# Moving ScalarE's rounding copies for the receptance product to the end of the step, and one copy ahead of the last square

## What was changed

In ScalarE's list, the four `left_hi` copies numbered 3 to 6, which stood among the squares of the step that uses them, now stand at the end of the step before, behind copies 0 to 2. `copy_first` stands ahead of the last `square` and not behind it. No other engine's list, buffer or semaphore is altered.

```diff
                 if has(n):
                     relu(s, n, 0)
                     square(s, n, 0)
-                    left_hi(s, n, 3)
                     square_hi(s, n, 0)
...
                 if has(n):
-                    left_hi(s, n, 4)
                     square_hi(s, n, 1)
                     relu(s, n, 2)
                     square(s, n, 2)
-                    left_hi(s, n, 5)
-                    left_hi(s, n, 6)
                     square_hi(s, n, 2)
                     relu(s, n, 3)
+                    copy_first(s)
                     square(s, n, 3)
-                    copy_first(s)
                 if has(n + 1):
                     transposed(s + 1, n + 1, 0)
...
                     mixed_hi(s + 1, n + 1, 3)
-                    for i in range(3):
+                    for i in range(7):
                         left_hi(s + 1, n + 1, i)
```

## What the kernel has to compute

```python
xn = layernorm(x)
x_prev = concat([zeros, xn[:, :-1]], axis=1)            # the token before
xr = mu_r * xn + (1 - mu_r) * x_prev
xk = mu_k * xn + (1 - mu_k) * x_prev
r = sigmoid(xr @ W_r.T)                                  # "receptance"
k_act = square(relu(xk @ W_k.T))
x = x + tanh(g_ffn) * r * (k_act @ W_v.T)
```

## The kernel as it stood

| what | before |
|---|---|
| time, median of 3 | 3591.72 us (3590.52 to 3591.91) |
| the profiled execution | 3596.28 us, span 3594.4 us |
| busy over the span: TensorE (PE) | 3456.2 us, 96% |
| VectorE (DVE) | 2712.4 us, 75% |
| ScalarE (ACT) | 2625.2 us, 73% |
| GpSimd (POOL) | 1906.4 us, 53% |
| TensorE busy in 2600 to 3500 us (channel mix) | 880.99 of 900 us, granted clock 1.00 |
| ScalarE busy in the same stretch | 588.15 us |
| VectorE busy in the same stretch | 663.28 us |

### Its profile

The page is one execution under the profiler, slowest core; times in us unless marked ns, Lnnn a source line. Parts: engine busy times, 40 slices in busy tenths (PEclk is TensorE's granted clock), DMA queues, the critical chain, the costliest instruction groups (busy, mean ns, idle before and its releaser), DMA issues. The chain is left out here.

```text
span 3594.4 us, 87772 instructions
## 1 busy us (share of the span) xinstructions
PE 3456.2 (96%) x28948; PEld 2930.2 (82%) x28948; DVE 2712.4 (75%) x5995; ACT 2625.2 (73%) x4556; POOL 1906.4 (53%) x1706
## 2 busy tenths in 40 slices
PE   5999999999999999999999999986999999999999
PEld 4788888888888888888888888865888888888888
DVE  6787777777777878777777778766777777777776
ACT  2777877878777788778787877875666666666664
POOL 2677776767676777777676767670212121212121
PEclk9999999999999999999999999988999999999999
DMA  4434444444444353444444444421111111111120
GB/s 131 132 117 142 121 137 123 136 123 132 131 123 140 113 146 116 142 118 139 124 134 125 129 134 119 128 95 65 54 64 61 56 70 47 70 47 70 47 70 36
DMA packets 412462, 377.94 MB, mean 105 GB/s; under 512 B 31857, under 2 KB 326897, under 8 KB 412402
## 3 DMA queue, kind: packets, MB, share of 16 engines
q1 hardware_dynamic: 412402, 377.16, 35.1%
HBM read 242.30 MB, written 134.22 MB: 105 GB/s over the span
## 5 line engine op out<-in xcount | busy, mean ns | idle before, releaser
L435 POOL TENSOR_TENSOR probs_lo<-probs,probs_hi 128x512 f16<-128x512 f32 x1024 | 1182.6, 1163 | 589.1 <-ACT probs L507 588.9
L500 ACT ACTIVATE probs_hi<-bank,exp_scale 128x512 f16<-128x512 f32 x1024 | 703.5, 687 | 247.3 <-PE bank L915 234.3
L507 ACT ACTIVATE probs<-bank,exp_scale 128x512 f32<-128x512 f32 x1024 | 706.6, 690 | 79.9 <-POOL probs_lo L435 79.9
L815 DVE TENSOR_REDUCE row_max<-bank 128x2 f32<-128x512 f32 x1024 | 666.2, 681 | 15.7 <-PE bank L956 12.9
L1310 POOL TENSOR_TENSOR tanh_r<-tanh_r,y_sb 128x512 f32<-128x512 f32 x128 | 174.0, 1390 | 867.1 <-DVE tanh_r L1539 867.1
L956 PE MATMUL bank<-k_stack,q_stack 96*128 96x256 f16 x2048 | 397.8, 276 | 7.0 <-DVE row_max L815 4.6
L915 PE MATMUL bank<-q_stack,k_stack 97*128 97x256 f16 x2048 | 394.1, 273 | 2.4 <-DMA q_stack<-max_row 1.4
L937 PE MATMUL bank<-v_sb,probs_hi 128*128 128x65 f16 x2048 | 320.4, 196 | 38.5 <-POOL probs_lo L435 25.5
L937 PEld LDWEIGHTS bank<-v_sb,probs_hi 128*128 128x128 f16 x2048 | 197.2, 96 | 174.5 <-issue 82.3
L986 PE MATMUL bank<-ctx_hi,wk_hi 128*128 128x256 f32 x1024 | 311.1, 304 | 12.3 <-POOL ctx_lo L444 10.5
L986 PE MATMUL bank<-xn_hi,wq_hi 128*128 128x256 f32 x1024 | 310.9, 304 | 0.1
(11 more groups left out here) (178 smaller groups left out, 11009.3 us busy)
## 6 DMA issues: line engine op xcount, KB each, us to landing
k_stack<-parts_dram SPq DMA_DIRECT2D x384, 128.0 KB, 2.8
q_stack<-parts_dram SPq DMA_DIRECT2D x384, 128.0 KB, 2.8
ctx_raw<-in_ctx_t SPq DMA_DIRECT2D x64, 512.0 KB, 4.4
x_sb<-in_x SPq DMA_DIRECT2D x128, 256.0 KB, 3.1
parts_dram<-parts_k SPq DMA_DIRECT2D x128, 256.0 KB, 3.1
parts_dram<-parts_q SPq DMA_DIRECT2D x128, 256.0 KB, 2.5
res<-in_x SPq DMA_DIRECT2D x128, 256.0 KB, 2.8
x_dram<-res SPq DMA_DIRECT2D x128, 256.0 KB, 2.9
```

Source lines behind the costliest of these rows:

```text
L435: nc.gpsimd.tensor_tensor(probs_lo[u % HALVES][:, :, :], probs[u % 2][:, :, :], probs_hi[u % HALVES][:, :, :], ALU.subtract).then_inc(prob ...
L500: nc.scalar.activation(probs_hi[u % HALVES][:, :, :].rearrange("p a t -> p (a t)"), st_bank[u % 2][:, :], ACT.Exp, scale=exp_scale[:, n % ...
L507: nc.scalar.activation(probs[u % 2][:, :, :].rearrange("p a t -> p (a t)"), st_bank[u % 2][:, :], ACT.Exp, scale=exp_scale[:, n % 2:n % 2 ...
L815: nc.vector.tensor_reduce(row_max[:, u, :], s_bank[u % 2][:, :].rearrange("p (j t) -> p j t", j=T), AX.X, ALU.max).then_inc(max_ready, 1)
```

## On the chip

Run time went down by 1.1%.

| what | before | after |
|---|---|---|
| time, median of 4 runs each, same chip | 3591.81 us (3590.52 to 3595.69) | 3552.58 us (3550.52 to 3554.51) |
| ratio, 95% interval | | 0.9885 (0.9873 to 0.9897) |
| span of the profiled execution | 3594.4 us | 3549.2 us |
| one step of the channel mix, TensorE start to start, median | 35.3 us | 34.1 us |

The kernel is 39.2 us faster by the medians, 41 us by the ratio. Of TensorE's two waits one is gone and the other is left in a single step. First the windows of the kernel after for 2550 to 3500 us, a stretch of channel-mix steps: busy us (and instructions) of each engine, granted clock, DMA share, GB/s. In the kernel before, the same stretch had 930.28 us of TensorE and 621.14 us of ScalarE.

The account below looks back on a forecast made before the run. TensorE was taken to set the channel mix's pace, busy 881 of 900 us; 25.2 us of idle time plus 10 us of extra stop cost gave up to 35 us, a little taken off: 3560 us, range 3552 to 3574.

Parts of the forecast that it names:

- both waits would vanish: TensorE's receptance stops at product 6 (VectorE's lower half) and product 2 (ScalarE's first-block copy) both go; 25.2 us idle.
- four more copies fit at the step's end: Four ScalarE copies, about 0.53 us each, fit before its 8.5 us wait for the keys, some 6 us to spare.
- the forecast of several us: VectorE's lower half for product 6 would be ready several us ahead of the product.
- as soon as product 1 is done: ScalarE's first-block copy would start at about 3005.0, not 3006.98, and end near 3005.6; product 2 near 3006.5.
- the way to a slower kernel that was named: ScalarE stands at the copy until product 1 is done, delaying a later product 0.5 us in 30 steps: 3607 us; slower 0.04.
- 25 us of idle time: TensorE's idle time at the stops before products 6 and 2, 14.8 and 10.4 us, 25.2 us in total, is saved.
- 10 us for what a stop costs beyond it: TensorE loses 0.49 us per stop where 0.33 us shows; the extra 0.16 us at 61 stops is 10 us.
- about 3 us off: A little taken off for a wait possibly reappearing at the joins behind; product 3 has only some 0.3 us of slack.
- the 35 us of the sum: TensorE's two stops together: 25.2 us idle plus 10 us beyond it, so up to 35 us gained.
- One step of the argument: On ScalarE, four copies of about 0.53 us each leave the crowded stretch, letting the first-block copy start earlier.
- one copy's 0.52 us would all but close it: Product 6, copies 5 and 6 back: copy 5 ends near 0.5 us earlier, stop at most 0.15 us, 3551 to 3557 us.

## Looking back

### Why the prediction had the cause right and the gain too small

The main cause of the outcome: TensorE paced the channel mix and stopped twice in each step, once for a lower half of a left factor (ahead of product 6), late because ScalarE made its upper half, copy 5, among the squares of the same step, and once for ScalarE's copy of the first block product (ahead of product 2). Each stop cost 0.60 us, though only about 0.35 us of it was shown as idle; the change removed both. TensorE's timeline gives 1.30 us less per step by the means (1.20 us by the medians; the stop at product 6 was longer in the first step, 2.8 us of idle time), 40 us in 31 steps, and the kernel got 39.2 us faster by the medians. Moving the upper halves alone took 34 us off, moving the copy alone 16 us. The two parts overlap, since the earlier upper halves bring the copy forward as well, by 1.0 us in the step.

That both waits would vanish, and that four more copies fit at the step's end, was right. TensorE's wait for the lower half went from 14.8 us to none and the one for the copy from 10.4 to 1.3 us; ScalarE's wait for the keys shrank from 8.5 to 6.1 us in a step and stayed a wait; the lower half for product 6 was ready 5.4 us ahead, as the forecast of several us had it. The copy was to start as soon as product 1 is done. It started directly behind the relu, 0.71 us behind the start of product 1's last matmul, and was still over 0.68 us before product 2. So ScalarE did not stand still at it, and the way to a slower kernel that was named (the later blocks pushed back by half a microsecond) did not arise: no wait is shown at the copy but in the last step.

The gain was forecast at 32 us, 3560 us in a range from 3552 to 3574: 25 us of idle time, 10 us for what a stop costs beyond it, and about 3 us off. The measured median lies at that range's very edge, and the measured ratio, put on the first time of before (3591.72 us), gives 3550.4 us, below it. Two terms of the sum were mis-sized, both to the same side:

- The price of a stop beyond its idle time was taken as 0.16 us at both stops, read at the one ahead of product 2 alone, as the distance from the last start before it to the first behind it. It measured 0.24 to 0.25 us: 0.60 us less per stage where the idle rows show 0.36 and 0.35 us. Over 61 stops the 0.08 us is 5 us, the whole difference between the 35 us of the sum and the 40 us found. Why the reading was short differs between the two stops.
  At product 2 the second matmul was left out. The weight load of the first one starts 0.03 us ahead of it, and not 0.11 us ahead as in the running product, and the next matmul starts 0.20 us later instead of 0.12.
  At product 6 the distance was not read at all. Transposes stand in front of it, and a product behind transposes starts with such a slow pair of matmuls (0.20 to 0.22 us apart) without a stop as well. From the first transpose to the product it was 0.96 us, and at the next transposes of the same step, where nothing is waited for, 0.35 us: 0.60 us lost where 0.36 us is shown, in the kernel before:

```profile
3004.71 0.60 PE L1668 MATMUL bank<-eye_sb,xn_f 128*128 128x128 f32 x4
3005.67 0.39 PE L1649 MATMUL bank<-fr_hi,mr_hi 128*128 128x256 f32 x1 [0.36 <-DVE mr_lo L1502]
...
3009.20 0.60 PE L1668 MATMUL bank<-eye_sb,xn_f 128*128 128x128 f32 x4
3009.55 0.36 PE L1649 MATMUL bank<-fr_hi,mr_hi 128*128 128x256 f32 x1
```

  The weight loads of the kernel before around the stop at product 2, where the first matmul of the product starts at 3007.70 us and the next at 3007.90:

```profile
3006.98 0.19 PEld L1649 LDWEIGHTS bank<-fr_hi,mr_lo 128*128 128x128 f32 x1
3007.67 0.19 PEld L1649 LDWEIGHTS bank<-fr_hi,mr_hi 128*128 128x128 f32 x1 [0.51 <-issue]
3007.78 0.19 PEld L1649 LDWEIGHTS bank<-fr_lo,mr_hi 128*128 128x128 f32 x1
```

- About 3 us was taken off for a wait that might appear anew at the joins behind. With the copy moved alone that wait did appear, at the join that frees product 3's bank, and cost 0.12 us a step, 3.7 us in all. With all four upper halves moved too it did not: the stage took 2.93 us as before. The lower halves that VectorE had made late in the step are then made early, and its joins come in time; with copies 5 and 6 put back the wait was there again, at 3.04 us.

One step of the argument did not hold, though the forecast did not hang on it: that the copies' leaving makes ScalarE earlier by their 0.53 us each. All four of them, 2.1 us, brought the copy of the first block only 1.0 us forward in its step while it stood behind the square (from 11.79 to 10.78 us behind the step's first relu). With copies 5 and 6 put back and only 3 and 4 gone, the stop at product 6 shrank by 0.12 us, though it had been expected that one copy's 0.52 us would all but close it, and the kernel took 3576.4 us. The time of copy 3 fell into a wait of ScalarE for VectorE's `centre` (the shift for the next step's normalisation), which was there already at 0.60 us and grew to 1.39, in part because GpSimd's instruction ahead of it took 0.4 us longer. Copies 5 and 6 gain because they themselves are made a step ahead.

The Trainium skill, "Perfetto Trace Analysis", section "Optimization Strategy", says to look for the gaps of the engine that limits, and that the same gap repeating can mean too little room in SBUF or PSUM for the next tile. This trace agrees with the first (two gaps in nearly every one of 31 steps, priced by the stage, were the channel mix's whole 40 us); its repeating gaps had another cause, the order of ScalarE's list, as no buffer was changed.

### What to carry to other kernels

Price a stop of the engine that sets the pace by the whole stage, start of one group to start of the next in a step with the stop and in a like stage without it; the idle time in the rows was only 0.35 of 0.60 us here, and stops of 0.12 and 0.21 us showed none at all in most steps. Work that has all its inputs, and a free buffer, a step early belongs in the idle time at that step's end, even when the engine that does it isn't the bottleneck, because its results come early. Time taken out ahead of a wait isn't gained; follow the list to the next wait before counting it.

### What the runs showed of the hardware

GpSimd's reciprocal root of 128x4 values took 1.02 us where it started 0.16 us ahead of VectorE's subtraction of 128x512 values, and 1.42 us where it started 0.15 us behind the start of that subtraction. The median over 32 steps is 1.02 us in the two kernels with copy 3 in its old place, and 1.42 us in the three with copy 3 moved (in the changed kernel's second profile too), in which VectorE doesn't wait for that copy. VectorE's subtraction took 0.69 us in either order. The Trainium skill, "SBUF — State Buffer", section "Who interferes with whom", says that the two engines share a pair of ports which one instruction holds alone, and that the order of issue decides which of them blocks. The trace agrees for GpSimd, which lost 0.40 us when VectorE was first; in the other order VectorE's row shows no loss, so that half isn't borne out here. That the ports were the cause was not tested by itself. In the changed kernel the 0.40 us made ScalarE's wait for `centre` longer and cost TensorE nothing; with copies 5 and 6 among the squares it took back most of the 0.52 us that copy 4's leaving would have given.
